# VectorE's second and third scan step placed behind the mixing of their slot

**Trace summary.** One profiled execution on the slowest core, in us unless ns is written; L12 is line 12 of the kernel. 1 busy time (PEld: TensorE's weight loads), 2 busy tenths in 40 slices (PEclk: granted clock), 3 DMA queues, 4 the chain that ended last, 5 costly groups with the idle time before them and its releaser, 6 DMA issues.

```text
span 1420.6 us, 16076 instructions
## 1 busy us (share of the span) xinstructions
PE 1235.8 (87%) x5453; PEld 631.9 (44%) x5453; DVE 810.5 (57%) x1193; ACT 715.3 (50%) x977; POOL 427.6 (30%) x451
## 2 busy tenths in 40 slices
PE   2785657999999998999899999999999988987997
PEld 0342423445345454545345454545445534553442
DVE  6855765555564756656564756665564543564333
ACT  4253445455664376535564386536654455425334
POOL 0062713304602082204702083205511262105200
PEclk9876768999999999999999999999999998997998
DMA  7116342201832057201831056302831072201102
GB/s 266 55 53 224 119 158 60 60 30 42 283 90 71 1 168 226 59 30 61 278 84 59 0 191 203 88 1 92 273 75 45 14 261 77 75 30 60 30 1 88
DMA packets 83168, 144.81 MB, mean 102 GB/s; under 512 B 25504, under 2 KB 58288, under 8 KB 80944
## 3 DMA queue, kind: packets, MB, share of 16 engines
q1 hardware_dynamic: 69392, 109.46, 24.3%
q0 software_dynamic: 12288, 34.68, 7.5%
q10 hardware_dynamic: 1440, 0.05, 0.1%
HBM read 92.19 MB, written 51.98 MB: 101 GB/s over the span
## 4 chain that ended last, share of the span: by engine, by line
PE 42%; issue 17%; POOL 12%; DVE 11%; ACT 10%; DMA 7%; SPq 1%; ACTq 0%; DVEq 0%; POOLq 0%
PE c_ps L812 12%; POOL rows L1695 7%; PE c_ps L636 6%; PE c_ps L637 6%; PE c_ps L638 6%; DMA x<-in_x 4%; POOL yg L1636 2%; POOL gate_p L1693 2%; PE b_ps L783 2%; PE b_ps L784 2%; ACT decay L1004 1%; DMA rows<-rows_sb,idx_a 1%; DVE decay L1431 1%; DVE d_rhs L1470 1%; PE c_ps L801 1%
## 5 line engine op out<-in xcount | busy, mean ns | idle before, releaser
L812 PE MATMUL c_ps<-u_xs,out_w 128*128 128x512 f32 x512 | 229.6, 601 | 4.2 <-ACT gr L1044 3.7
L636 PE MATMUL c_ps<-xn,in_w 128*128 128x512 f16 x448 | 171.5, 383 | 12.7 <-ACT gr L1044 11.4
L637 PE MATMUL c_ps<-xn,in_w 128*128 128x512 f16 x448 | 171.1, 382 | 0.0
L638 PE MATMUL c_ps<-xn,in_w 128*128 128x512 f16 x448 | 170.8, 381 | 0.0
L1695 POOL DMA_INDIRECT rows<-rows_sb,idx_a x128 | 150.8, 1178 | 33.5 <-issue 28.8
L1636 POOL DMA_INDIRECT yg<-y_rows,idx_c x128 | 147.7, 1154 | 37.8 <-issue 36.9
L812 PEld LDWEIGHTS c_ps<-u_xs,out_w 128*128 128x128 f32 x512 | 97.2, 192 | 120.4 <-issue 105.4
L1063 ACT ACTIVATE gr<-c_ps,out_b 128x512 f32<-128x512 f32 x64 | 44.0, 687 | 202.1 <-PE c_ps L812 202.1
L636 PE MATMUL a_ps<-decay,in_w 128*128 128x512 f16 x256 | 105.0, 410 | 32.9 <-ACT u_xs L982 17.6
L1615 POOL TENSOR_TENSOR rs<-gv,cst 128x4 f32<-128x4 f32 (+1 forms) x11 | 15.0, 1363 | 371.4 <-DVE gv L1297 371.4
L1666 POOL TENSOR_TENSOR w_own<-w_end,cst 128x256 f32<-128x256 f32 x16 | 10.0, 622 | 349.5 <-DVE w_end L1444 349.5
(11 more groups left out here) (215 smaller groups left out, 2370.6 us busy)
## 6 DMA issues: line engine op xcount, KB each, us to landing
xp<-rows SPq DMA_DIRECT2D x16, 1092.0 KB, 7.4
xa<-in_x SPq DMA_DIRECT2D x8, 2048.0 KB, 9.7
y_rows<-xp SPq DMA_DIRECT2D x16, 1024.0 KB, 4.6
x<-in_x SPq DMA_DIRECT2D x28, 512.0 KB, 5.2
rows_sb<-c_rows SPq DMA_DIRECT2D x56, 256.0 KB, 4.6
out<-x SPq DMA_DIRECT2D x28, 512.0 KB, 3.0
xn<-in_in_w SPq DMA_DIRECT2D x1, 2048.0 KB, 7.8
rows<-rows_sb,idx_a POOLq DMA_INDIRECT x128
```

Source lines behind the costliest of these rows:

```text
L636: nc.tensor.matmul(out, w[:, 0, kt, cols], hi[kt], start=kt == 0, stop=False)
L637: nc.tensor.matmul(out, w[:, 0, kt, cols], lo[kt], start=False, stop=False)
L638: mm = nc.tensor.matmul(out, w[:, 1, kt, cols], hi[kt], start=False, stop=kt == KT - 1)
L812: mm = nc.tensor.matmul(c_ps[c_bank(c, use)][:, :], out_w[:, kt, m * P:(m + 1) * P], u[:, kt, :], start=kt == 0, stop=kt == KT - 1)
```

**Starting point.**

- time, median of 3 runs: 1422.36 us (1421.32 to 1423.3)
- the profiled execution: 1422.41 us, span 1420.6 us
- TensorE (PE) busy: 1235.8 us, 87%
- VectorE (DVE) busy: 810.5 us, 57%
- ScalarE (ACT) busy: 715.3 us, 50%
- GpSimd (POOL) busy: 427.6 us, 30%
- granted TensorE clock, mean: 0.932
- TensorE waits for `wide` of L1474: 11.8 us, 4 times, longest 8.2 us

**Reference program.**

```python
def L0(x, ...):                                   # x: 8 x 512 x 32 x 32, after a group norm
    xz = silu(einsum('oc,bchw->bohw', in_proj_w, x) + in_proj_b)
    x_ssm, res, gate = split(xz, 3, axis=1)       # 512 channels each
    xf = silu(depthwise_conv3(x_ssm) + dw_b)      # along the 1024 tokens
    dbc = dbc_w @ xf + dbc_b                      # per head: dt, B (8 states), C (8 states)
    # two heads; tokens permuted by a Moebius order, then a selective scan:
    #   h = exp(dt*A) * h + dt*B * x ;  y = C . h + D * x
    y = unpermute(scan(permute(xf), softplus(dt), A, B, C, D))
    y = y * silu(gate) + res
    return silu(out_proj_w @ y + out_proj_b)
x = x + L0(gn(x)); x = x + (L1_weight @ gn(x) + L1_bias)
```

**Patch.** On VectorE alone, steps 1 and 2 of a head's scan are issued after the mixing's instructions of the same slot, no longer ahead of them. Steps 0 and the last stay ahead, and the other engines' programs stay as they are. No instruction is added, removed or resized.

```diff
--- before.py
+++ after.py
@@ -459,7 +459,7 @@
 
             return isinstance(b, int) and b in (0, 1, NB - 1)
 
-        def mixer(scan_step, mixing, late, fill, stats=None, exps_early=False):
+        def mixer(scan_step, mixing, late, fill, stats=None, exps_early=False, behind=()):
 
             def mix(a0, b, c):
                 for n in range(NN):
@@ -477,13 +477,16 @@
                                 scan_step(b, 1, 0)
                             if slot - shift in STEP_AT and not (exps_early and not last_batch(b)
                                                                and not (isinstance(b, int) and b == 1) and n == 1 and STEP_AT[slot] == 0):
-                                scan_step(b, n, STEP_AT[slot - shift])
+                                if STEP_AT[slot - shift] not in behind:
+                                    scan_step(b, n, STEP_AT[slot - shift])
                             elif slot == (2 * KT - 1 if shift else LAST_SLOT) and (n == 0 or alone(b)):
                                 scan_step(b, n, LAST_STEP)
                         if isinstance(b, int) and b == 0 and not (n == 0 and slot == 2 * KT - 1):
                             fill(n, slot)
                         if c is not None:
                             mixing(c, n, slot)
+                        if b is not None and slot - shift in STEP_AT and STEP_AT[slot - shift] in behind:
+                            scan_step(b, n, STEP_AT[slot - shift])
                         if stats and a0 is not None and n == NN - 1 and slot >= KT:
                             stats(a0, slot - KT)
             return mix
@@ -1595,7 +1598,7 @@
                 for kt in range(KT):
                     split_xa(0, kt)
 
-            run(dve, prologue, front, mixer(scan_step, mixing, late, fill, norm_stats), tail, fin)
+            run(dve, prologue, front, mixer(scan_step, mixing, late, fill, norm_stats, behind=(1, 2)), tail, fin)
 
 
         @block.gpsimd
```

**Predicted.** TensorE was taken to set the pace in the mixing. The terms were +10.9 - 2.2 = +8.7 us, plus an estimated 1 us for the lower clock, giving 1432 us, range 1428 to 1437.

**After the run.** The edit cost 0.66% of the run time.

| | before | after |
|---|---|---|
| time, median | 1422.83 us (1421.32 to 1423.66, 4 runs) | 1431.45 us (1430.81 to 1432.6, 4 runs) |
| profiled span | 1420.6 us | 1429.9 us |
| TensorE waits for `wide` (the block matrix), 4 waits | 11.8 us | 22.9 us |
| granted TensorE clock, mean of the span | 0.932 | 0.933 |

The kernel became slower: ratio 1.0066, 95% interval 1.005 to 1.0082, or 8.6 us. Lines of after are three higher than those of before.

What follows compares the result with a forecast made beforehand.

Steps and rivals of the forecast that it cites:

- The loss in the second and last batch: Shifted scans: VectorE's second step waits for ScalarE's eviction, so TensorE idles 5.4 us more, twice: 10.9 us.
- The lower clock behind the wait: Products after the longer idle time in the shifted stretches run at the lower clock: an estimated 1 us.
- The gain in the steady loop: Output projection's last operand comes 1.2 us earlier: 0.4 us five times, perhaps 0.3 us in second halves; 2.2 us gained.
- The block matrix in the steady loop: Ready at about 753.9, just ahead of the product reading it near 754.2, so nothing is lost there.
- The way to the other side: Shifted stretches' loss given back at a later wait; only the 2.2 us gain stays, 1420.2 us; faster by over 0.2%: 4%.

**Why the prediction was right, and where its sizes were off.**

**The loss in the second and last batch: right in place and mechanism.** The forecast was that in the halves in which these two batches' scans stand two slots later, VectorE's second step would wait for ScalarE's eviction of an output projection, instead of running while TensorE computes it. TensorE would then wait 5.4 us more, twice, for the block matrix, with nothing else to do. This is the main cause of the outcome. TensorE's wait went from 0.20 to 5.51 and 5.53 us, and with the steps moved in these two places alone the kernel took 1436.2 us against 1421.9, 14.3 us more. With the second step put back ahead there, the wait was 2.37 us and the kernel took 1425.2 us. So 3.1 us of each added wait come from the second step and 2.2 from the third: each now stands behind an eviction that it doesn't need and the two mixing instructions that use it. For the third step these two instructions are most of it, 1.4 us, and the wait for the eviction 0.8 us. The Trainium skill, "PSUM — Partial Sum Buffer", section "Engine vs sequencer instructions", has the queues of ScalarE, VectorE and GpSimd as strictly first in, first out. The trace agrees: VectorE idled 4.03 us, until 269.37, with the second step behind the waiting instruction; that step had run without a wait while it stood ahead.

**The lower clock behind the wait: right in kind, too small.** The forecast added 1 us for both places, though its own figure (8 matmuls at 5.40 us instead of 3.60) prices one such stretch at 1.8 us. In the 5 us behind the wait the granted clock was 0.53 in the second batch and 0.57 in the last, and the last step's products took 9.3 and 9.1 us where they had taken 7.0, so 4.4 us in all. From the copy of `dsum` to the next normalisation mean the two batches took 7.3 and 7.0 us more in the trace, not 5.4. A kernel with 5.3 us of filler matmuls in each wait didn't get this back. The products were at full speed again, but the clock fell behind the next wait, of 2.02 us, and the kernel took 1432.3 us, no less than the 1431.5 of the changed one.

**The gain in the steady loop: right in mechanism, its stall right in size, the whole too small.** The forecast was 2.2 us, as the output projection's last operand no longer comes late behind the third step. The stall went as described: the first 16 output matmuls take 7.03 us in all five batches, where they took 7.41 to 7.43 in four and 7.23 in the fifth (it is scanned in the first unrolled step behind the loop), and 7.22 in the last batch's second half. In the second batch's second half all 32 take 13.90 us where they took 14.09, so 2.2 us in sum. But with the change in the steady places alone the kernel took 1416.8 us, 5.1 us less (interval 3.3 to 7.3). With the third step alone moved there it was 1418.9 us, so the gain is mostly that step's.

The rest isn't the stall. In the traces, from the first product with the block matrix of the third batch to that of the seventh, four steps of the pipeline took 632.0 us before and 634.8 with the steps moved in the two shifted halves alone. In the five traces in which at least the third step is moved in the loop they took 628.7 to 629.5 us. So at least 2.5 us is gained there, of which 1.4 is the stall:

```profile
436.93:1068.93 632.00, 595.34 (x2689) 306.82 (x2688) 380.81 (x528) 351.79 (x484) 208.26 (x225) 0.98 0.35 109
```

```profile
432.62:1061.74 629.12, 593.01 (x2689) 307.15 (x2689) 378.99 (x529) 351.78 (x484) 223.88 (x225) 0.98 0.35 109
```

(The kernel before, then the one with the steady places alone.) Most of the remainder is likely the lower clock: in these four steps 32 and 36 of the f16 products start 427 ns before the next, instead of 215 or 216, with the old order, and 20 to 26 in the five others; 6 fewer are 6 x 0.21 = 1.3 us. In the whole trace they are 123 before and 106 with the steady places alone, but 9 of these 17 stand where both kernels still run the same instructions in the same order. One such stretch, before and then with the steady places alone, at the same work in the front of the sixth batch:

```profile
704.00:711.00 7.00, 7.00 (x22) 2.63 (x21) 6.89 (x9) 6.21 (x8) 4.29 (x4) 0.64 0.90 303
```

```profile
699.21:706.21 7.00, 7.00 (x28) 2.86 (x27) 6.89 (x10) 6.75 (x9) 6.14 (x4) 0.84 0.86 300
```

TensorE runs the same instructions there. Its wait ahead of them was 4.27 us before and 3.85 us here; with the third step alone moved it was 4.79 us, and the granted clock of the same stretch 0.61. So the clock of one such place isn't fixed by the change, and why the four steps together have less of the lower clock is not shown. What of the 5.1 us these steps don't account for stays open; part of it can be chance: the two profiled executions were already 3.6 us apart at the second batch's block-matrix products, up to which both kernels run the same instructions in the same order.

**The block matrix in the steady loop: right.** It was forecast to be ready just ahead of its reader. It came at 757.7 us, and TensorE didn't wait for it.

**The total.** The forecast sum was +10.9 - 2.2 + 1, 1432 us with its rounding, and 1431.45 was measured. That it was so close is luck: two terms were too small in opposite directions, 14.3 measured for the loss where 11.9 stood, and 5.1 for the gain where 2.2 stood. The way to the other side, that the loss is given back later, didn't happen: the two parts, run alone, add up to +9.2 us against 8.6.

**What to carry to other kernels.**

Where independent work is laid between the slots of a pipeline on an engine that works in order, look at what the instructions it is put behind wait for in each kind of slot. In slots with long products the scan step costs little behind the mixing and frees an operand; in slots that end in an eviction it should be ahead, since it fills that wait (here the one was worth 5.1 us, of which 2.2 is the stall that went, and the other cost 14.3). Unrolled first and last rounds with another schedule deserve their own reading: two of the fourteen halves that have both a scan and a mixing made the whole loss.

**What the runs showed of the hardware that wasn't expected.**

- A wait of TensorE costs more than its length: 5.51 us idle, then 2.3 us more for the products at the lower clock. Behind 2.37 us of idle time, in the kernel with the second step put back ahead, the clock fell as well: 0.66 in the first 5 us of the products, which took 8.7 us.
- Whether the clock falls isn't a property of one wait. The same wait of 2.0 us for ScalarE was followed by a granted clock of 1.00 in the changed kernel and 0.64 when the wait before it had been filled. The same 7 us of work in one front of the steady loop ran at 0.64 before the change, at 0.84 with both steps moved in the steady places and at 0.61 with the third alone. So an estimate of some 4 us either way for the clock belongs in the range of any change that shifts work in time: the runs of the kernel before alone went from 1416.6 to 1425.9 us.
- Executions differ even where the instructions are the same. Up to VectorE's copy of `dsum` for the second batch all seven kernels run the same instructions in the same order, and that copy starts at 246.6 to 249.5 us, behind 31 to 39 of the f16 products at 427 ns. The Trainium skill, "TensorE: Matmul & The Clock Gate", Part 1 on the clock gate, says that the number of matmuls at the lower rate as a kernel starts varies from run to run with the phase of the activity monitor. The differing counts agree; no run here shows the phase.
